# A decoder kernel: rows of stacked q and k interleaved by block, first loads of the plan ordered by issue, new table of shifts

## The edit

1. Each of the six blocks of q or k parts was copied to 16 partitions in a row (`DH * j` to `DH * j + DH`). Now it goes to every sixth partition of 96, from partition j on; the blocks are interleaved. Bytes and number of transfers are the same, and so is the sum that the matmul forms.
2. The plan's loads at the start were chained by dependence, each ready when the one before had landed. They are now chained by `after`: ready when the one before has been issued. The waits in the kernel are not touched, as SyncE had none between these loads.
3. In the plan, the time on the line of a stack transfer is 650 ns instead of 1050 (q) or 1200 (k), and a transfer lands no sooner than 1100 ns after its issue ended.
4. The table HURRY has other values for nearly all stages and units. With 2 and 3 it gives another order of operations on every engine and other PSUM banks.

```diff
--- before.py
+++ after.py
@@ -163,7 +163,7 @@
 
     HOP = {"act": 25, "dve": 25, "pool": 75, "pe": 50, "sp": 20}
     DRAINING = {"act": 115, "dve": 95, "pool": 50, "pe": 170, "sp": 0}
-    FETCH, LANDING = 1400, 450
+    FETCH, LANDING, TAIL = 1400, 450, 1100
     PATIENCE = {"act": 0, "dve": 250, "pool": 150, "pe": 0, "sp": 250}
     EAGER = 5.0
     STAGE = {**dict.fromkeys(("stats", "rstd", "norm", "turn_x", "take_x"), "front"),
@@ -171,26 +171,27 @@
              **dict.fromkeys(("scores", "exp", "weigh_v", "weigh_p", "values", "save"), "weights"),
              **dict.fromkeys(("gather", "norm_o", "turn_o", "take_o", "out", "add", "residual"), "merge"),
              **dict.fromkeys(("project_v", "take_v"), "v")}
-    HURRY = {**{("other", n): v for n, v in {0: 1500, 1: 6700, 2: 1800, 3: -10200, 4: 1800, 5: -300, 6: -2300, 8: -19200, 9: 6800, 11: 8300}.items()},
-              **{("front", n): v for n, v in {1: 72400, 2: 476000, 3: 18900, 4: -35700, 5: -258600, 6: 97400, 8: 2500, 9: 40600, 10: -2800, 11: 139200}.items()},
-              **{("merge", n): v for n, v in {0: 61400, 1: -4300, 2: 1800, 5: 96400, 6: -400, 8: 12100, 9: -1000}.items()},
-              **{("q", n): v for n, v in {0: 2900, 1: -93200, 2: -53600, 3: 10800, 6: 51700, 7: 27200, 8: 664500, 9: 372400}.items()},
-              **{("k", n): v for n, v in {0: 1400, 1: -195400, 2: 9000, 3: -4300, 6: -3000, 7: -5400, 8: 95800, 9: -700}.items()},
-              **{("v", n): v for n, v in {0: -5000, 1: -3400, 2: -89400, 3: 18100, 6: -113600, 7: 900, 9: -39900}.items()},
-              **{("search", n): v for n, v in {0: -127800, 2: -46100, 6: -200, 7: -900, 8: 2500, 9: 1200}.items()},
-              **{("weights", n): v for n, v in {1: -527200, 2: 700, 3: 200, 6: -2400, 7: -400, 8: -2600, 9: 1600}.items()}}
+    HURRY = {**{("front", n): v for n, v in {10: 38500, 0: -10500, 2: 41200, 3: 13100, 4: 19900, 5: 118900, 6: 25400, 8: 11200, 9: 1400}.items()},
+             **{("k", n): v for n, v in {0: -2500, 1: 481000, 3: -135600, 6: 17500, 7: -9000, 9: 69400}.items()},
+             **{("merge", n): v for n, v in {0: 173000, 1: 19200, 2: 27900, 3: -1800, 4: 164000, 5: 500, 6: 24800, 7: 27400, 8: 6800, 9: 41600}.items()},
+             **{("other", n): v for n, v in {10: -1300, 11: 100, 0: 71200, 1: 28500, 2: 574100, 3: -14600, 4: -3500, 6: 879800, 7: -17200, 8: -10500}.items()},
+             **{("q", n): v for n, v in {0: -1300, 2: 327000, 6: 53500, 7: 31200, 8: 330000, 9: 705500}.items()},
+             **{("search", n): v for n, v in {0: 31900, 2: 1200, 3: 1800, 6: -6000, 7: 3700, 8: -2100, 9: -500}.items()},
+             **{("v", n): v for n, v in {0: 884000, 1: 474000, 2: 973800, 3: 12300, 6: 400, 7: -700, 8: 622200}.items()},
+             **{("weights", n): v for n, v in {0: 200, 1: -7700, 2: -100, 3: 1800, 6: 1600, 7: -4900, 8: -3000, 9: -2900}.items()}}
     TABLE, SWITCH = {"exp": "exp", "total": "exp", "silu": "silu", "gelu": "gelu"}, 1300
 
     def __init__(self):
-        self.engine, self.cost, self.late, self.deps, self.drain, self.work = {}, {}, {}, {}, {}, {}
+        self.engine, self.cost, self.late, self.deps, self.drain, self.work, self.after = {}, {}, {}, {}, {}, {}, {}
         self.describe()
         self.schedule()
 
-    def op(self, name, engine, cost, deps=(), late=None, drain=None, work=0):
+    def op(self, name, engine, cost, deps=(), late=None, drain=None, work=0, after=()):
         self.engine[name], self.cost[name] = engine, cost
         self.late[name] = self.DRAINING[engine] if late is None else late
         self.work[name] = work
         self.deps[name] = [d for d in deps if d is not None]
+        self.after[name] = list(after)
         if drain:
             self.drain[name] = drain
 
@@ -198,18 +199,18 @@
         act, dve, pool = (lambda c: 55 + 0.84 * c), (lambda c: 62 + 1.05 * c), (lambda c: 100 + 2.05 * c)
         op = self.op
         op(("load_x", 0), "sp", 500, work=1200)
-        op(("load_qk", 0), "sp", 500, [("load_x", 0)], work=2500)
-        op(("load_ident",), "sp", 500, [("load_qk", 0)], work=300)
-        op(("load_bias", 0), "sp", 500, [("load_ident",)], work=200)
-        op(("load_x", 1), "sp", 500, [("load_bias", 0)], work=1200)
-        op(("load_rope", 0), "sp", 600, [("load_x", 1)], work=1300)
-        op(("load_vo", 0), "sp", 1050, [("load_rope", 0)], work=2800)
-        op(("load_rope", 1), "sp", 600, [("load_vo", 0)], work=1300)
-        op(("load_consts",), "sp", 1800, [("load_rope", 1)], work=1500)
-        op(("load_ctx",), "sp", 650, [("load_consts",)], work=2500)
-        op(("load_qk", 1), "sp", 500, [("load_ctx",), ("stack", 0, "q", 0)], work=2500)
-        op(("load_bias", 1), "sp", 500, [("load_qk", 1)], work=200)
-        op(("load_vo", 1), "sp", 1050, [("load_bias", 1), ("stack", 0, "k", 2)], work=2800)
+        op(("load_qk", 0), "sp", 500, after=[("load_x", 0)], work=2500)
+        op(("load_ident",), "sp", 500, after=[("load_qk", 0)], work=300)
+        op(("load_bias", 0), "sp", 500, after=[("load_ident",)], work=200)
+        op(("load_x", 1), "sp", 500, after=[("load_bias", 0)], work=1200)
+        op(("load_rope", 0), "sp", 600, after=[("load_x", 1)], work=1300)
+        op(("load_vo", 0), "sp", 1050, after=[("load_rope", 0)], work=2800)
+        op(("load_rope", 1), "sp", 600, after=[("load_vo", 0)], work=1300)
+        op(("load_consts",), "sp", 1800, after=[("load_rope", 1)], work=1500)
+        op(("load_ctx",), "sp", 650, after=[("load_consts",)], work=2500)
+        op(("load_qk", 1), "sp", 500, after=[("load_ctx",), ("stack", 0, "q", 0)], work=2500)
+        op(("load_bias", 1), "sp", 500, after=[("load_qk", 1)], work=200)
+        op(("load_vo", 1), "sp", 1050, after=[("load_bias", 1), ("stack", 0, "k", 2)], work=2800)
         for a in (2, 3):
             free = [("out", second_half(a - 2)), ("add", second_half(a - 2))]
             op(("load_qk", a), "sp", 500, free, work=2500)
@@ -280,7 +281,7 @@
             if x == "q":
                 op(("slopes", n), "sp", 480, free, work=100)
             for part, made in enumerate(("cast1", "cast2", "part2")):
-                op(("stack", n, x, part), "sp", (3 - part) * 640, [(made, n, x)] + free, work=(3 - part) * (1050 if x == "q" else 1200))
+                op(("stack", n, x, part), "sp", (3 - part) * 640, [(made, n, x)] + free, work=(3 - part) * 650)
         op(("project_v", n), "pe", 1800, [("load_ctx",) if cross else ("take_x", n), ("load_vo", a)], drain=("take_v", n))
         op(("take_v", n), "dve", dve(512), [("project_v", n)] + ([("values", *last_cell(second_half(a - 2)))] if a >= 2 else []))
         stacked = [("slopes", n)] + [("stack", m, x, part) for part in range(3) for x, ms in (("q", [n]), ("k", key_units(n))) for m in ms]
@@ -373,9 +374,10 @@
 
     def schedule(self):
         users = {}
-        for name, deps in self.deps.items():
-            for d in deps:
-                users.setdefault(d, []).append(name)
+        for name in self.deps:
+            for d in self.deps[name] + self.after[name]:
+                if name not in users.setdefault(d, []):
+                    users[d].append(name)
         rank = {}
 
         def path(name):
@@ -396,9 +398,9 @@
             if len(name) > 1:
                 stage = self.STAGE.get(name[0], name[2] if len(name) > 2 and name[2] in ("q", "k") else "other")
                 rank[name] += self.HURRY.get((stage, name[1]), 0)
-        left = {name: len(set(deps)) for name, deps in self.deps.items()}
+        left = {name: len(set(deps)) + len(self.after[name]) for name, deps in self.deps.items()}
         ready = {name: 0.0 for name, n in left.items() if n == 0}
-        free, done, line, loaded = {e: 0.0 for e in self.HOP}, {}, 0.0, "exp"
+        free, done, issued, line, loaded = {e: 0.0 for e in self.HOP}, {}, {}, 0.0, "exp"
         self.order = {e: [] for e in self.HOP}
         self.bank, self.banks, self.before_in_bank = {}, [[] for _ in range(RING)], {}
         while ready:
@@ -423,11 +425,11 @@
             if e == "act":
                 loaded = self.TABLE.get(name[0], loaded)
             del ready[name]
-            free[e] = start + self.cost[name]
+            free[e] = issued[name] = start + self.cost[name]
             done[name] = free[e] + self.late[name]
             if self.work[name]:
                 line = max(start + self.FETCH, line) + self.work[name]
-                done[name] = line + self.LANDING
+                done[name] = max(line + self.LANDING, free[e] + self.TAIL)
             self.order[e].append(name)
             if name in self.drain:
                 i = room[1]
@@ -436,10 +438,10 @@
                     self.before_in_bank[name] = self.drain[self.banks[i][-1]]
                 self.banks[i].append(name)
             for y in users.get(name, []):
-                if name in self.deps[y]:
-                    left[y] -= 1
-                    if left[y] == 0:
```

(7 more changed lines are left out.)

## The program it belongs to

```python
x = x + _L0_attn_ref(_layernorm(x), ...)              # rotary q and k, causal softmax
x = x + _L0_xattn_ref(ctx_1024, _layernorm(x), ...)   # x=ctx_1024 gives k and v, latents=_layernorm(x) gives q
x = x + _L0_ffn_ref(_layernorm(x), ...)               # gate, silu, up, down (768 wide)
x = x + _L1_attn_ref(_layernorm(x), ...)              # causal, with the bias below
x = x + _L1_xattn_ref(_layernorm(x), ctx_1024, ctx_1024, group_prob, mask, ...)
x = x + _L1_ffn_ref(_layernorm(x), ...)               # ternary weights, 8-bit activations, 1024 wide

# each attention, per head:
att = jnp.einsum('bhqd,bhkd->bhqk', q, k) / math.sqrt(16)
att = att + bias                                      # L1_attn: slope_h * (key pos - query pos); L1_xattn: mask
att = softmax(att)
att = att * group_prob                                # L1_xattn only
y = jnp.einsum('bhqk,bhkd->bhqd', att, v)
```

## Baseline

| | before |
|---|---|
| time, median of 3 runs | 403.02 us (400.79 to 403.71) |
| profiled execution, span of the slowest core | 402.9 us |
| spans of the 8 cores | 394.7 to 402.9 us |
| TensorE busy | 340.6 us (85%) |
| VectorE busy | 285.7 us (71%) |
| ScalarE busy | 226.7 us (56%) |
| GpSimd busy | 97.1 us (24%) |
| DMA queue of SyncE (q1) | 23.81 MB, 37.0% of 16 engines' span |
| chain that ended last, by engine | PE 41%, VectorE 24%, DMA 14%, ScalarE 8%, issue 6% |

### One profiled run, no edit

How to read it: one execution, slowest core, us unless ns; L and a number is a source line. 1 busy time by engine, 2 the same in 40 slices (tenths; PEclk the granted TensorE clock), 3 DMA queues, 4 the chain that set the end, 5 groups by cost and what they waited for, 6 DMA issues and landing times.

```text
span 402.9 us, 7206 instructions; the slowest of 8 cores (394.7 to 402.9 us)
## 1 busy us (share of the span) xinstructions
PE 340.6 (85%) x2618; PEld 198.5 (49%) x2618; DVE 285.7 (71%) x638; ACT 226.7 (56%) x494; POOL 97.1 (24%) x94
## 2 busy tenths in 40 slices
PE   1933698599999999989995989999999999996574
PEld 0722454366455444568784655554454434452343
DVE  4584638174599697341532787997999999999585
ACT  1232155355657868743350364476789889983442
POOL 1473031230001000012420120020154557565000
PEclk9985899599999999999999888999999999999859
DMA  7389949595215300224699493005006000000001
GB/s 195 87 105 146 147 61 230 85 113 83 28 20 157 42 4 2 89 69 118 85 116 153 147 119 31 2 10 74 3 2 80 2 1 3 3 2 0 0 0 54
DMA packets 33382, 26.88 MB, mean 67 GB/s; under 512 B 3882, under 2 KB 31786, under 8 KB 33322
## 3 DMA queue, kind: packets, MB, share of 16 engines
q1 hardware_dynamic: 30964, 23.81, 37.0%
q0 software_dynamic: 2384, 2.62, 3.9%
HBM read 14.95 MB, written 0.52 MB: 38 GB/s over the span
## 4 chain that ended last, share of the span: by engine, by line
PE 41%; DVE 24%; DMA 14%; ACT 8%; issue 6%; SPq 4%; POOL 2%; ACTq 0%; DVEq 0%; POOLq 0%
DMA ks<-parts_k 8%; PE e L1265 8%; PE acc L1304 7%; PE bank L1237 6%; PE bank L1205 6%; DVE bank L1008 5%; DVE top L1011 5%; SPq L629 4%; DVE wprobs L782 3%; PE bank L1322 3%; ACT probs L849 3%; DMA qs<-parts_q 3%; PE bank L1335 2%; ACT bank L859 2%; DMA ident<-in_ident 2%
## 5 line engine op out<-in xcount | busy, mean ns | idle before, releaser
L849 ACT ACTIVATE probs<-e 128x512 f32<-128x512 f32 x224 | 118.1, 565 | 37.3 <-PE e L1268 16.3
L1011 DVE TENSOR_REDUCE top<-bank 128x1 f32<-128x512 f32 (+3 forms) x152 | 90.4, 653 | 26.3 <-PE bank L1241 19.7
L1265 PE MATMUL e<-qs,ks 101*128 101x256 bf16 x448 | 82.0, 272 | 8.3 <-DMA qs<-mrows 6.2
L1237 PE MATMUL bank<-ks,qs 98*128 98x512 bf16 (+3 forms) x256 | 72.8, 354 | 19.0 <-DMA qs<-in_slopes 12.7
L1265 PEld LDWEIGHTS e<-qs,ks 101*128 101x128 bf16 x448 | 35.3, 99 | 52.0 <-ACT probs L849 21.3
L782 POOL TENSOR_TENSOR wprobs<-probs,gT 128x512 f32<-128x512 f32 x32 | 44.4, 1398 | 52.3 <-ACT probs L849 28.5
L1304 PE MATMUL acc<-probs,v 128*32 128x256 f32 (+1 forms) x640 | 49.2, 379 | 0.2 <-ACT probs L849 0.2
L1237 PEld LDWEIGHTS bank<-ks,qs 98*128 98x128 bf16 x256 | 24.3, 102 | 48.9 <-issue 26.1
L1008 DVE CUSTOM_DVE_ANT_0 bank<-bank,mneg 128x512 f32<-128x512 f32 x64 | 42.6, 711 | 2.6 <-PE bank L1237 2.5
L732 POOL TENSOR_SCALAR veps<-mv 128x2 f32<-128x2 f32 x12 | 3.0, 253 | 142.7 <-DVE mv L942 142.7
L859 ACT ACTIVATE bank<-bank,top 128x512 f32<-128x512 f32 x48 | 31.8, 669 | 1.2 <-DVE top L1008 1.2
(11 more groups left out here) (122 smaller groups left out, 512.7 us busy)
## 6 DMA issues: line engine op xcount, KB each, us to landing
qs<-parts_q SPq DMA_DIRECT2D x48, 128.0 KB, 5.0
ks<-parts_k SPq DMA_DIRECT2D x48, 128.0 KB, 6.2
weights<-in_w_attn SPq DMA_DIRECT2D x8, 512.0 KB, 6.1
ffn_area<-in_w SPq DMA_DIRECT2D x2, 1024.0 KB, 7.7
bias_row<-in_b_attn SPq DMA_DIRECT2D x4, 256.0 KB, 8.4
gT<-in_gT SPq DMA_DIRECT2D x1, 1024.0 KB, 5.3
ffn_area<-in_w_down POOLq DMA_DIRECT2D x1, 768.0 KB, 19.0
x<-in_x SPq DMA_DIRECT2D x2, 256.0 KB, 5.0
```

Of the source, the lines that this page charges most:

```text
L849: nc.scalar.activation(self.probs[:, u % PROBS, 2 * i:2 * i + 2, q0:], self.e[(2 * u + i) % E_BANKS][:, :, q0:], ACT.Exp, scale=ISCALE).th ...
L1011: ins = nc.vector.tensor_reduce(out, bank[:, 0:keys * len(heads)].rearrange("p (h c) -> p h c", c=keys), AX.X, ALU.max)
L1237: ins = mm(bank[:, k * keys:(k + 1) * keys], self.qs[0:K_SEARCH, half_of(n), h, qt * P:(qt + 1) * P], self.ks[0:K_SEARCH, attention_of(n) ...
L1265: ins = mm(e[:, hh, q0:], self.ks[0:K_ALL, attention_of(n) % 2, h, kt * P:(kt + 1) * P], self.qs[0:K_ALL, half_of(n), h, q0:], start=hh == ...
```

## Forecast, written ahead of the run

TensorE was busy for 340.6 of 402.9 us, leaving about 62 us idle to win, with VectorE bounding the end from 280 us; 403.0 less 5 (copies) and 2 (order) gave 396 us, range 387 to 404.

## On the chip

The edit saved 5.7% of the run time.

The changed kernel takes 379.77 us (median of 4 runs, 378.65 to 380.9) against 403.37 us of the kernel before: a ratio of 0.943, 95% interval 0.939 to 0.948, or 23.6 us less. The forecast was 396 us (387 to 404): the direction was right, the size far too small.

What follows compares the result with a forecast made beforehand.

Steps and rivals of the forecast that it cites:

- TensorE's idle time around the copies: About 62 us of the 402.9 us span, TensorE idle; the change can win only there or by a better order.
- Reading the 12.7 us: TensorE's wait at the start, taken to be for the first stack of copies although the row names the slopes.
- the four long k copies in the chain: Copies of 7.37, 9.22, 5.48 and 10.35 us; a stack's last copy sets when search matmuls can begin.
- some 9 us in the chain: Four k copies each save 1.5 to 3 us; perhaps half reaches the end, about 5 us, mostly at the start.
- little would come through in the middle and nothing at the end: TensorE has other work mid-kernel; from 280 us on VectorE bounds the end, which gets nothing from the copies.
- the new order would be worth 2 us: The plan's new order, made with transfer times nearer the rows, saves 2 us more, with a large spread either way.
- the danger that an order suits the plan's costs and not the chip's: Waits like that of 4.4 us appear in two places, copies win little: 408 us; chance of slower by over 1%, 0.12.

## Looking back

### Why the forecast had the direction and missed the size

**The main cause.** The copies of q and k parts into the stacked tiles were bound by the way into 16 neighbouring partitions. With the rows interleaved, and the order of every engine left as it was, the kernel took 391.0 us instead of 404.1: 13.1 us. A copy then lands in 2.4 to 2.6 us (median of the q and of the k copies) instead of 5.0 and 6.2, and the queue holds the DMA engines for 23.7% of the span instead of 37.0% for the same bytes. The other 11.2 us, from 391.0 to 379.8, come from the new order of the plan, and only on top of the fast copies: the new order alone, with the rows as they were, took 418.7 us. (Together that is 24.3 us beside the 23.6 of the comparison of the two kernels, as the kernel before took 404.1 us in one set of runs and 403.4 in the other.) What counts is how the rows lie and not over how many partitions they reach, as two runs with the new order show: copies into every second of 32 partitions landed in 2.8 us (k), into every third of 48 in 4.0 us.

**That TensorE's idle time around the copies was the place to win: right.** The stretch up to the first output projection fell from 79.3 to 68.5 us by the interleaved rows alone, for the same matmul work (47.6 and 46.9 us). The wait ahead of the first search, 12.7 us, fell to 7.9, and the one for the first row maxima from 5.1 to 2.6.

**Reading the 12.7 us, which the profile puts down to the small load of slopes, as a wait for the copies: right.** The slopes are issued on SyncE behind the last k copy. Nothing about them was changed, and the wait fell by 4.8 us when only the copies got faster.

**That the four long k copies in the chain cost time because the search matmuls begin only when the last copy of a stack has landed: in the chain true of one of the four.** After the copy of 10.35 us the chain goes on with the search matmuls. After those of 7.37, 9.22 and 5.48 us it goes on with ScalarE, which waited for the copies to land before it could write the next k parts into the tile that they read (for the first of them TensorE waited as well). With the rows alone interleaved these waits of ScalarE fell from 16.4 to 6.1 us. The forecast left this path out.

**That some 9 us in the chain would be saved and half of it, 5 us, would reach the end: this is the first of two steps that failed.** Faster copies alone brought 13.1 us. The estimate took the excess of the last copies over the median of 6.2 us as the part that could go, and let the median fall a little. But the median was itself made of the same limit, and with it nearly every copy of the kernel was slow. The fastest k copy of before landed in 3.6 us, and with the rows interleaved the fastest takes 2.3 and the median 2.6. Issues follow each other every 0.6 us, and in a flat piece of the trace before the copies run at 111 to 119 GB/s, so that one of 128 KB takes 1.1 to 1.2 us (131,072 bytes over the rate) and each in a row of six waits for those ahead of it: six q copies issued from 270.4 us on landed in 3.4, 3.9, 4.4, 4.9, 5.4 and 5.5 us. With the rows interleaved the same six took 2.4 to 2.5 us each, and the rate, 194 to 217 GB/s, is that at which they are issued; the row no longer grows. In the chain the share of all DMA pieces fell from 14% of the span to 3%. Copies off the chain, and what is queued behind them, gain as well, which four pieces of the chain can't show: ScalarE waited less for the tile, and the small copy of row maxima, whose bytes and rows nobody changed, held TensorE for 5.1 us in unit 0 and then for 2.6.

**That little would come through in the middle and nothing at the end: right.** The stretch with the k copies of 10.35 and 5.48 us of the chain went from 81.7 to 80.8 us with the rows alone: a wait of 4.4 us for k parts disappeared, and two waits, of 2.3 us for a normalisation on VectorE and of 1.4 us that the profile puts down to no engine, came up. From 291.7 us on, before, and from 277.8 us on, with the rows alone, both kernels take 111.2 us.

**That the new order would be worth 2 us: the second step that failed, it was 11.2 us on top of the fast copies.** No row stood behind the 2 us. The place is visible between the kernel with only the rows interleaved and the whole change. Rows alone, then the whole change (stretch in us, length, busy and count of PE, PEld, DVE, ACT, POOL, clock, DMA share, GB/s), up to the output projections of units 3 and 6:

```profile
103.70:161.90 58.20, 56.53 (x496) 26.87 (x495) 43.42 (x98) 43.44 (x89) 3.44 (x6) 1.00 0.18 57
161.90:242.70 80.80, 74.62 (x501) 56.31 (x501) 45.77 (x87) 31.52 (x64) 14.53 (x16) 0.92 0.37 102
```

```profile
100.60:162.70 62.10, 61.79 (x551) 32.82 (x548) 43.10 (x95) 44.13 (x86) 3.44 (x6) 1.00 0.20 53
162.70:229.60 66.90, 63.27 (x447) 47.97 (x445) 42.49 (x87) 29.35 (x62) 15.38 (x16) 0.97 0.48 124
```

Both reach the output projection of unit 3 at about 162 us. But the new order has done more by then: 551 matmuls in the stretch instead of 496, and 0.3 us idle instead of 1.7. Gate and up projections of the feed-forward block, which the old order ran after 162 us, stand under the last cells of unit 3's attention from 150 us on. The next stretch has 54 matmuls less, 2.6 us less idle time, and takes 66.9 us instead of 80.8. That is 13.9 us, of which some is given back later (the stretch up to the last output projections takes 86.9 us instead of 83.9).

**The order belongs to the costs it was chosen with.** Four runs bear on it. New costs and no shifts at all: 422.6 us. New shifts and costs, but the plan's first loads chained by landing: 399.6 us. New plan with slow copies: 418.7 us, with TensorE waiting 13.9 us for k parts instead of 2.6. All together: 379.8 us. The forecast had named the danger that an order suits the plan's costs and not the chip's, with 408 us; the new plan with the copies left slow is that case, and at 418.7 us was worse still. It didn't come true because the copies on the chip had become what the plan's costs said.

**The clock** followed the order. In the first 40 us the granted clock was 0.84 before, 0.82 with the rows alone and 0.93 after. The first four search matmuls took 0.59 us after 12.65 us idle (before), 0.58 after 7.92 us idle (rows alone), and 0.38 after 1.64 us idle (after), with the context's projections in the gap. The higher clock goes with the filled gap. Over the whole span TensorE was busy for 339.3 us with the rows alone, at a mean granted clock of 0.943, and for 332.6 us with the whole change, at 0.960, for the same matmuls: 6.7 of the 12.1 us between the two spans are busy time, and 5.4 are idle time. How much of the 6.7 us is the clock was not measured by itself.

### What to carry to other kernels

A landing time that grows from one copy of a row to the next is a queue (3.4 to 5.5 us over six copies here), and its median is no floor: look at the rate while the queue is full, and if it is flat and low (111 to 119 GB/s here), ask which partitions are written. A long landing time by itself is no such sign, as the copies that no longer queued still took 2.4 us with issues 0.6 us apart. An index order that the computation leaves free, such as rows of a contraction, is a free way to spread such a copy: every second partition did nearly as well here as every sixth, 382.0 and 379.8 us. And when an order is chosen with a model of costs, measure the cost change and the order change apart and together; here they were worth 13 us, a loss of 15 us, and together a gain of 24 us.

### What the runs showed of the hardware that I had not expected

A wider span is not the same as a faster copy: every third of 48 partitions landed k copies in 4.0 us, every second of 32 in 2.8 us. By the Trainium skill, page SBUF — State Buffer, section on Door 1, partitions in one aligned group of four share a port, and so does the group 32 further on; from this, an estimate for the fullest port of one copy is four rows with neighbours, two with every second or sixth, and three with every third within partitions 0 to 47, while the number of ports reached is eight both there and with every second row. The landing times agree with the ranking by the fullest port: the number of ports reached, the same in both, doesn't tell 4.0 from 2.8 us.

The other surprise is the size of the interaction: one line that moves rows was worth 13 us under one order of work and 39 us under another, on the same chip and with the same bytes.
